# A fused four-block transformer step on one core: other first loads, the rope table as a step of row 0, the gate-bias split at the end of half A, an early table load

## The diff under test

- ORDER is another string throughout: it begins with rows 0, 1 and 2 on ScalarE, where the one before began with rows 2, 0, 1.
- The rope table, and the masks and one-hot matrix that it needs, are no longer made ahead of all steps; the table is a step of row 0 behind its projection and the transpose of its context.
- The gate-bias split, 9 VectorE operations, moves to the end of row 0's half A, just before the mask row; its work area moves from the third slot's buffers to a stretch of the weight ring, and the sync engine waits for it before it loads the memory weights there.
- The constants are loaded on ScalarE's queue ahead of the projection weights; x of rows 1 and 2 is loaded before the positions and the context; the gate bias is loaded after the last weights of half A.
- ScalarE applies one exponential to a column of 128 values at the start, so that its table is loaded then.
- TensorE begins when the constants are there and waits for the masks in the rope-table step.

Of the string only the first line is shown.

```diff
--- before.py
+++ after.py
@@ -91,10 +91,12 @@
             step(f"{m}.t", [f"{m}.mcT"]), step(f"{m}.g", [f"{m}.gate"]), step(f"{m}.f"), step(f"{m}.q"), step(f"{m}.n")]
 
 
+ROPE_TABLE = step("rope.table", ["rope"])
 HALF_A = [
     *norm_steps("in"),
     step("qkv", ["qk", "v"], []),
     step("enc.T", ["encT"]),
+    ROPE_TABLE,
     step("rope.r", [], ["qk", "v"]),
     step("enc.k", ["ckv"]),
     step("rope.T", ["qkT"]),
@@ -129,43 +131,42 @@
     step("w2", ["w2"]),
     *memory_steps("m1"),
 ]
-ROPE_TABLE = step("rope.table", ["rope"])
-
-
-ORDER = ("CAa1B1ba0Aaa00A0ABa0Ab1B0A0Ba2cAa01A1bbBc1b0B1abBbb1ABa2Cc0a1BAcb21cC0C0a0AA0aaA2Ab2bBaa10a02AAC0CAA0cABaa0a"
...
+ORDER = ("01ABa20ba0a1CbAaCaAA100cBBA0ccAccB00a11Aa2A1ac01bba0BbBbBbA1Bb1A0ba0a1aBB1AA0b1Ab0BaaA0b120AaAB0Ba10a0AAb001"
...
 
 
 def listed():
 
 
-    steps = [("A", *s) for s in HALF_A] + [("B", *s) for s in HALF_B]
-    rest = {e: [iter(steps) for _ in range(B)] for e in ("pe", "act", "dve")}
+    def steps(r):
+        return iter([(h, *(s if r == 0 or s != ROPE_TABLE else step("rope.table"))) for h, half in (("A", HALF_A), ("B", HALF_B))
+                     for s in half])
+    rest = {e: [steps(r) for r in range(B)] for e in ("pe", "act", "dve")}
     whose = {chr(ord(c) + r): (e, r) for c, e in (("0", "pe"), ("A", "act"), ("a", "dve")) for r in range(B)}
-    return [(e, 0, "A", *ROPE_TABLE) for e in rest] + [(*whose[c], *next(rest[whose[c][0]][whose[c][1]])) for c in ORDER]
+    return [(*whose[c], *next(rest[whose[c][0]][whose[c][1]])) for c in ORDER]
 
 
 class Plan:
@@ -273,6 +274,7 @@
         causal = sb("causal", [P, P], BF16)
         onesb = sb("onesb", [3, P], BF16)
         minus_half = sb("minus_half", [P, 1])
+        warm = sb("warm", [P, 1])
 
 
         w_ring_1 = sb("w_ring_1", [P, 4096])
@@ -314,8 +316,8 @@
         bank = [ctx.enter_context(nc.psum_tensor(f"bank{k}", [P, 512], F32)) for k in range(8)]
 
 
-        b_gate = slots[2].work_1[0:3, :].rearrange("p (k n) -> p k n", k=2)
-        b_part = slots[2].work_2[0:3, 0:256].bitcast(BF16).rearrange("p (k n) -> p k n", k=2)
+        b_gate = w_ring_3[0:3, 1024:1536].rearrange("p (k n) -> p k n", k=2)
+        b_part = w_ring_3[0:3, 1536:1792].bitcast(BF16).rearrange("p (k n) -> p k n", k=2)
         pos_i = slots[2].work_2[:, 256:384].bitcast(I32)
         pos_f, pos_g = slots[2].on_a[:, 0:T], slots[2].on_a[:, T:2 * T]
 
@@ -368,18 +370,15 @@
                 sp.dma_start(x[:, r, :], t["x"][r]).then_inc(x_loaded[r], 16)
 
             load_x(0)
-            get("const", cst[:], t["constants"])
             get("types", tt_i[:, 0, :], t["types_T"])
             sp.wait_ge(pool_setup, 1)
             get("types", tt_i[0:T - 1, 1, :], t["types_T"][1:T, :])
             get("cols", cols[:].rearrange("p k c -> p (k c)"), t["columns"])
+            load_x(1)
             get("pos", pos_i, t["pos_1xS"][0].partition_broadcast(P))
+            load_x(2)
             get("enc", enc, t["ctx_1024"].rearrange("b t n -> t b n"))
-            load_x(1)
             get("ckv", w_ckv[:], t["L0_xattn_ckv_w"])
-            for k, b in enumerate((1, 3)):
-                get("bias", b_gate[:, k, :], t[f"L{b}_xattn_b_gate"].partition_broadcast(3))
-            load_x(2)
             get("dense", w_dense[:, :, 0:H], chunks(t["L0_xattn_v_dense"]))
             get("dense", w_dense[:, :, H:2 * H], chunks(t["L0_xattn_l_dense"]))
             get("cross", w_cq[:], chunks(t["L0_xattn_cq_w"]))
@@ -394,6 +393,8 @@
                 w = t[f"L0_xattn_{n}_down"]
                 get("down", w_down[:, 0:FFC - 1, e * H:(e + 1) * H], chunks(w[0:(FFC - 1) * P, :]))
                 get("down", w_down[0:FFL, FFC - 1, e * H:(e + 1) * H], w[(FFC - 1) * P:FF, :])
+            for k, b in enumerate((1, 3)):
+                get("bias", b_gate[:, k, :], t[f"L{b}_xattn_b_gate"].partition_broadcast(3))
             get("mask", mm_u8[:], t["mask_BxS2_bk0"].rearrange("b t -> (b t)").unsqueeze(0))
             get("small", gates[:, 0:1], t["L2_xattn_attn_gate"].partition_broadcast(P))
             get("small", gates[:, 1:2], t["L2_xattn_ff_gate"].partition_broadcast(P))
@@ -403,6 +404,7 @@
 
             last = {name: w for w, _, name in walk["pe"]}
             wait_filled(sp, last["enc.T"], "encT")
+            sp.wait_ge(dve_setup, DVE_SETUP)
             for k, b in enumerate((1, 3)):
                 get("m", w_memT[:, k, :], t[f"L{b}_xattn_W_mem"])
                 get("m", w_gateT[:, k], chunks(t[f"L{b}_xattn_W_gate"]))
@@ -475,8 +477,12 @@
         def _(act):
             copy, exp, tanh = ACT.Copy, ACT.Exp, ACT.Tanh
 
+            act.dma_start(cst[:], t["constants"]).then_inc(loaded["const"], 16)
             act.dma_start(w_qkv[:, 0], chunks(t["L0_xattn_v_qkv"])).then_inc(loaded["self"], 16)
             act.dma_start(w_qkv[:, 1], chunks(t["L0_xattn_l_qkv"])).then_inc(loaded["self"], 16)
+
+            act.wait_ge(pool_setup, 3)
+            nc.scalar.activation(warm[:], minus_half[:], exp)
             act.wait_ge(loaded["const"], 16)
 
             def evacuate(w, name, to, of=lambda b: b[:, :], func=copy, **kw):
@@ -667,12 +673,11 @@
             setup(nc.vector.tensor_scalar(tt_f[:], tt_i[:], 1.0, None, ALU.is_equal))
             setup(nc.vector.tensor_tensor(vm_all[:, 0, :], tt_f[:, 0, :], tt_f[:, 1, :], ALU.mult))
             setup(nc.vector.tensor_scalar(vm_all[:, 1, :], vm_all[:, 0, :], -1.0, 1.0, ALU.mult, ALU.add))
-            dve.wait_ge(loaded["const"], 16)
-            nc.vector.tensor_copy(identb[:], ident).then_inc(masks_ready, 1)
-            nc.vector.tensor_copy(causal[:], cst[:, C_CAUSAL:C_CAUSAL + P]).then_inc(masks_ready, 1)
-
             def positions():
 
+                dve.wait_ge(loaded["const"], 16)
+                nc.vector.tensor_copy(identb[:], ident).then_inc(masks_ready, 1)
+                nc.vector.tensor_copy(causal[:], cst[:, C_CAUSAL:C_CAUSAL + P]).then_inc(masks_ready, 1)
                 dve.wait_ge(loaded["pos"], 16)
                 setup(nc.vector.tensor_copy(pos_f, pos_i))
                 setup(nc.vector.tensor_scalar(pos_g, pos_f, 0.0, float(T), ALU.is_lt, ALU.mult))
@@ -691,8 +696,6 @@
                     else:
                         setup(nc.vector.scalar_tensor_tensor(b_parts[:], b_part, mine, b_parts[:], ALU.mult, ALU.add))
                     setup(nc.vector.tensor_tensor(b_gate, b_gate, b_part, ALU.subtract))
-
-            positions()
 
             def attention(w, a, stage, n):
                 half, turn, per, width = ATT[a]
@@ -795,12 +798,13 @@
                     attention(w, what, n[0], int(n[1]))
                 elif what in BLOCKS:
                     memory(w, what, n)
-                elif name == "rope.table":
+                elif name == "enc.T" and w.row == 0:
+                    positions()
+                elif name == "rope.table" and w.row == 0:
                     b = wait_filled(dve, w, "rope")
                     i = nc.vector.tensor_copy(rope[:], b[:, 0:2 * DS])
                     i.then_inc(gone(w, "rope"), 1)
                     wait_evacuated(dve, w, "rope")
-                    bias_parts()
                 elif name == "enc.k":
 
                     dve.wait_ge(sig["v_hi_a"], w.at(2, 2))
@@ -893,6 +897,7 @@
                         .then_inc(gone(w, name), 1)
                     wait_evacuated(dve, w, name)
                 if w.row == 0 and name == "down":
+                    bias_parts()
                     dve.wait_ge(loaded["mask"], 16)
                     nc.vector.tensor_scalar(mrow[:].rearrange("p b t -> p (b t)"), mm_u8[:], -NEG, NEG, ALU.mult, ALU.add)\
                         .then_inc(mrow_ready, 1)
@@ -904,7 +909,7 @@
         def _(pe):
             mm = nc.tensor.matmul
 
-            pe.wait_ge(masks_ready, 2)
+            pe.wait_ge(loaded["const"], 16)
             known = set()
 
             def need(group, n):
@@ -1052,10 +1057,11 @@
                     attention(w, what, n[0], int(n[1]))
                 elif what in BLOCKS:
                     memory(w, what, n)
-                elif name == "rope.table":
+                elif name == "rope.table" and w.row == 0:
                     pe.wait_ge(onehot_ready, 1)
                     product(w, "rope", 2 * DS, [(pos_g, cst[:, C_COS:C_COS + 2 * DS])])
                     pe.wait_ge(pool_setup, POOL_SETUP)
+                    pe.wait_ge(masks_ready, 2)
                 elif name == "enc.T":
                     need("enc", 1)
                     turn(w, "encT", [enc[:, w.row, :]])
```

More of the change, by code:

```diff
@@ new lines @@
+ORDER = ("01ABa20ba0a1CbAaCaAA100cBBA0ccAccB00a11Aa2A1ac01bba0BbBbBbA1Bb1A0ba0a1aBB1AA0b1Ab0BaaA0b120AaAB0Ba10a0AAb001"
+         "AbBaAA0a1Ba11AaCA0bbabaB0AAaaa0200B2ACBBA1ACCa01B1bbbC1cBabbAAb1a2ab10b00A20A2b1BBa2C1a0A1BaBB00BBaa1A00cbbc"
+         "AAC02B11Baa0AAA0bCb12bB0a0aaccAc1ABA00aab2AA0AaC1AAa0Ba2ba0a0C1aAa1b0A0Aa0B20aACbccA1a0aa12ABBb10C22b1A2CcBc"
```

(22 more changed lines are left out.)

## What the kernel has to compute

```python
def reference(x, ctx, pos, types, media_mask, ...):
    # block 0: decoder layer, two experts chosen per token
    vm = (types[:, :-1] == 1) & (types[:, 1:] == 1)      # last token: False
    n = rms_norm(x, ln_in_w)
    q, k, v = split(where(vm, n @ v_qkv, n @ l_qkv))     # 16 heads of 16
    q, k = q * cos[pos] + rotate_half(q) * sin[pos], ... # rope table by position
    a = softmax(causal(q @ k.T / 4)) @ v
    x = x + where(vm, a @ v_dense, a @ l_dense)
    ck, cv = split(ctx @ ckv_w)                          # 16 heads of 8
    x = x + softmax((rms_norm(x) @ cq_w) @ ck.T / sqrt(8)) @ cv @ cdense_w
    n = rms_norm(x, ln_post_attn_w)
    x = x + where(vm, silu(n @ v_gate) * (n @ v_up) @ v_down,
                      silu(n @ l_gate) * (n @ l_up) @ l_down)   # 688 wide
    # blocks 1 and 3: gated memory fusion
    m = ctx @ W_mem.T
    c = softmax(x @ m.T / 16) @ m
    g = sigmoid(concat(x, c) @ W_gate.T + b_gate)
    x = rms_norm(x + g * c, norm_w)
    # block 2, between them: cross attention with gates
    x = x + tanh(attn_gate) * (masked attention, 16 heads of 64, over ctx) @ Wo
    x = x + tanh(ff_gate) * gelu(layernorm(x) @ W1) @ W2
    return x
```

## The kernel as it stood

| what | before |
|---|---|
| median of 3 runs (lowest, highest) | 683.37 us (682.2, 683.85) |
| the profiled execution, its time / its span | 683.43 us / 681.6 us |
| TensorE busy | 618.5 us (91%) |
| VectorE busy | 371.5 us (55%) |
| ScalarE busy | 329.4 us (48%) |
| GpSimd busy | 74.3 us (11%) |
| mean granted clock of TensorE | 0.98 |
| chain that ended last, by engine | PE 76%, ACT 9%, DVE 9%, issue 3%, POOL, SPq and DMA 1% each |

### Profiler output for the unedited kernel

One profiled execution on the slowest core, in us unless ns is written; L12 is line 12 of the kernel. 1 busy time (PEld: TensorE's weight loads), 2 busy tenths in 40 slices (PEclk: granted clock), 3 DMA queues, 4 the chain that ended last, 5 costly groups with the idle time before them and its releaser, 6 DMA issues.

```text
span 681.6 us, 12578 instructions
## 1 busy us (share of the span) xinstructions
PE 618.5 (91%) x4882; PEld 486.4 (71%) x4882; DVE 371.5 (55%) x925; ACT 329.4 (48%) x950; POOL 74.3 (11%) x177
## 2 busy tenths in 40 slices
PE   0797789999988999989899999999999999999995
PEld 0465476687756858558687777888888788787894
DVE  2477566755467574686535265363366354444713
ACT  1265673643367436465523254653463745347432
POOL 1100000000000000000003005001203200141000
PEclk9998799999988999999999999999999999999998
DMA  8700000000000000040100500000000000000000
GB/s 244 272 1 1 0 2 1 1 1 1 1 2 1 1 0 2 0 139 4 61 0 2 185 2 1 2 10 1 1 17 2 1 1 9 9 1 2 2 0 25
DMA packets 12983, 17.19 MB, mean 25 GB/s; under 512 B 1431, under 2 KB 10750, under 8 KB 12798
## 3 DMA queue, kind: packets, MB, share of 16 engines
q1 hardware_dynamic: 12382, 14.82, 6.6%
q10 hardware_dynamic: 544, 1.57, 0.6%
HBM read 15.35 MB, written 1.05 MB: 24 GB/s over the span
## 4 chain that ended last, share of the span: by engine, by line
PE 76%; ACT 9%; DVE 9%; issue 3%; SPq 1%; DMA 1%; POOL 1%; POOLq 0%; ACTq 0%
PE bank L941 27%; PE bank L1102 13%; PE bank L949 11%; PE bank L932 10%; PE bank L1111 6%; ACT pr L515 3%; PE bank L1012 3%; PE bank L976 2%; DVE mx L703 2%; ACT g L525 2%; DVE pT_lo L709 1%; PE bank L983 1%; ACT pT_hi L509 1%; ACT g L484 1%; PE bank L1017 1%
## 5 line engine op out<-in xcount | busy, mean ns | idle before, releaser
L941 PE MATMUL bank<-w_ring,g 128*128 128x256 f32 (+1 forms) x544 | 152.1, 429 | 6.0 <-ACT g L525 2.8
L941 PEld LDWEIGHTS bank<-w_ring,g 128*128 128x128 f32 x544 | 101.3, 192 | 42.2 <-issue 30.8
L515 ACT ACTIVATE pr<-bank,mx 128x128 f32<-128x128 f32 x384 | 108.0, 378 | 40.1 <-DVE mx L703 39.5
L484 ACT ACTIVATE g<-bank 128x256 f32<-128x256 f32 (+2 forms) x136 | 56.1, 428 | 112.6 <-PE bank L949 53.1
L709 DVE TENSOR_TENSOR pT_lo<-bank,pT_hi 128x512 f16<-128x512 f32 x96 | 65.4, 686 | 47.4 <-ACT pT_hi L509 47.0
L1102 PE MATMUL bank<-g,w_ring 128*128 128x128 f32 x768 | 89.0, 276 | 1.4 <-ACT g L525 1.1
L1102 PEld LDWEIGHTS bank<-g,w_ring 128*128 128x128 f32 x768 | 87.1, 192 | 3.6 <-issue 3.1
L932 PE MATMUL bank<-cst,g 128*128 128x128 f32 (+1 forms) x344 | 62.0, 293 | 15.1 <-DVE g L751 7.3
L703 DVE TENSOR_REDUCE mx<-bank 128x4 f32<-128x512 f32 x96 | 63.6, 682 | 21.8 <-PE bank L983 11.9
L446 POOL TENSOR_SCALAR vare<-var 128x1 f32<-128x1 f32 x56 | 11.4, 204 | 556.6 <-ACT g L499 471.6
L932 PE MATMUL bank<-cst,pr 128*128 128x128 f32 x384 | 60.0, 282 | 9.5 <-ACT pr L515 9.3
(11 more groups left out here) (129 smaller groups left out, 833.7 us busy)
## 6 DMA issues: line engine op xcount, KB each, us to landing
w_ring<-in_L_xattn_W SPq DMA_DIRECT2D x2, 1024.0 KB, 8.8
x<-in_x SPq DMA_DIRECT2D x8, 128.0 KB, 4.6
w_ring<-in_L_xattn_W_gate SPq DMA_DIRECT2D x2, 512.0 KB, 4.9
w_ring<-in_L_xattn_Wkv SPq DMA_DIRECT2D x1, 1024.0 KB, 7.9
w_ring<-in_L_xattn_Wq SPq DMA_DIRECT2D x1, 1024.0 KB, 4.9
w_ring<-in_L_xattn_Wo SPq DMA_DIRECT2D x1, 1024.0 KB, 5.5
out<-x SPq DMA_DIRECT2D x8, 128.0 KB, 1.7
w_ring<-in_L_xattn_v_qkv ACTq DMA_DIRECT2D x1, 768.0 KB, 4.6
```

Source lines behind the costliest of these rows:

```text
L484: nc.scalar.activation(to, of(b), func, **kw).then_inc(gone(w, name), 1)
L515: i = nc.scalar.activation(m.pr[:, n % 2, h * P:(h + 1) * P], b[:, h * P:(h + 1) * P], exp, bias=m.mx[:, n % 3, h:h + 1])
L941: i = mm(b[:, 0:width], stationary, moving, start=k == 0, stop=k == len(pairs) - 1)
```

## A guess before measuring

TensorE was taken to bound the kernel, busy 618.5 of 681.6 us. An 8 us earlier start, mostly reaching the end, gave 683.4 - 8 = about 675 us; predicted 675.0 us, range 668.5 to 681.0.

## Timing with the edit

Faster: a run takes 0.59% less time than it did.

The changed kernel takes 678.78 us (median of 5 runs, 677.25 to 679.42) against 683.37 us before. The ratio is 0.9941 with a 95% interval of 0.992 to 0.9962: faster by 0.6%, or 4.6 us, where 8 us were forecast. The profiled execution took 678.95 us, with a span of 677.1 us against 681.6.

What follows compares the result with a forecast made beforehand.

Steps and rivals of the forecast that it cites:

- should hide: VectorE, end of row 0's half A, about half busy: the gate-bias work moved there, 5.4 us, was to cost nothing.
- The start: TensorE's first 20.5 us: first projection at about 14.8 instead of 22.74 us, 8 us earlier, held by ScalarE's new order.
- The weights were there: TensorE's first 120 us: no load among its waits before, so an earlier start was expected to find its weights.
- The early table load: ScalarE at the start: the 1.28 us table load was to be done before any x row lands.
- Most of it reaches the end: TensorE nearly full from 100 to 660 us, so most of the 8 us should reach the end: about 675 us.
- The case against: All engines' orders rewritten: waits or reduced clock give the 8 us back, ending at 685 us; chance of slower 0.07.
- The other half of that case: Another reduced-clock stretch like 60 to 100 us, 0.83 granted there, at most some 7 us, could give the gain back.

## Review

### Why the prediction had the direction right and the size wrong

**The main cause of the 4.6 us, where 8 were forecast.** The change starts TensorE's first projection 9.8 us earlier, and then spends more than half of that by putting the gate-bias split (5.4 us of VectorE) directly ahead of a row scaling that TensorE waits for. TensorE waits 7.38 us there, from 101 to 109 us. With the same nine operations, and the mask row of 0.6 us that stood behind them, put into idle stretches of VectorE between 125 and 158 us and all else as changed, the wait is 1.39 us and the kernel takes 671.25 us instead of 678.78. Of these 7.5 us the shorter wait explains 6.0. The same move with the order of the kernel before took a wait of 4.30 us away and 4.6 us off the time (685.53 to 680.93 us).

**The step that failed: the moved split "should hide".** The forecast took it from VectorE's average, about half busy from 100 to 660 us. That share was right (305.8 of 560 us after the change) and says nothing of one place in the queue. VectorE takes its steps in the listed order, and the step listed next with work in it is the scaling of row 3, which feeds a transpose on TensorE. The kernel before showed this in its timeline: row 0's sum at 113.56 us, row 3's scaling at 115.07, with only the mask row in between. It was through at 115.79 and TensorE used it at 116.80, so there was about 1 us of room; of 5.4 us put there some 4.4 had to land on TensorE, an estimate from these times, and with the split put there in that order TensorE waited 4.30 us. In the new order there is no room: even with nothing put there TensorE waits 1.39 us. The Trainium skill ("DVE: scalar operands, raw-bit mode, write accounting and state across instructions", section "5. Flops that outlive an instruction") says that VectorE's queue is one in-order queue. The trace agrees: the row scaling at 107.97 us starts only when the split and the mask row are through, while its reciprocal root had been ready since 97.7 us.

**The start: 1.8 us too small, and one chain was missing.** The forecast put the first projection at 14.8 us, held by row 2's x, whose squares stand on ScalarE ahead of row 0's transposes. It came at 12.96 us, so the gain at the start was 9.8 us instead of 8. Row 2's x was in use at 11.52 us and not at 13.3, because its load was issued at 6.42 us and not at 8.2: the 7 KB of norm weights ahead of it began 0.6 us earlier, with the constants gone from that queue, and held the queue for 3.43 us where they had held it for 4.62. From issue to use x took 5.1 us, as the forecast said. The forecast does not name the token types. They were used at 9.29 us; row 0's scaling and TensorE's transposes follow them, and the first four transposes end near 11.9 us (an estimate: begun at 10.79, and four took 1.09 us with the split in three parts). ScalarE had read the sums of row 2's squares from 11.84 us on and copied the transposes out at 11.97, so both chains ended together here. With the split in three parts, where the types were used at 8.17 us, ScalarE was through first and waited 0.15 us for the transposes, and the projection began at 11.95 us. The weights were there, as forecast: TensorE's waits of the first 120 us name no load. The early table load (2.16 to 3.44 us) was out of the way as forecast; its share was not measured alone. The Trainium skill gives 1283 ns for such a load ("ScalarE: Activation LUTs", "What ACT_TABLE_LOAD costs"), and the trace agrees with 1.28 us.

**"Most of it reaches the end": right, once the split is away.** With the split spread out, the first projection came 10.8 us earlier (11.95 against 22.74), row 3's scaling 14.2 us earlier than before the change (100.92 against 115.07) and the span ended 12.6 us earlier (669.0 against 681.6). With the split in one piece the lead went from 12.5 us ahead of it to 7.1 us behind it and to 4.5 us at the end. Where the last 2.6 us went was not taken apart.

**The case against: a worse interleave ending at 685 us.** It did not happen to the new order, but it is what happens without it. The changed kernel with the order of the kernel before takes 685.5 us, 0.3% slower than before the change. There the scaling of row 1 stands on VectorE behind the rope table, which now waits for row 0's projection, so the lead of 6.7 us at the first projection is 3.6 us at the second; ahead of the split it is 4.6 us, and behind it row 3's scaling is 0.9 us late. The new order is worth 6.8 us with the split in one piece (685.5 to 678.8) and 9.7 us with it in three parts (680.9 to 671.3). The other half of that case, a stretch at a reduced clock such as 60 to 100 us, did not get worse: 0.91 was granted there after the change and 0.83 before. The prediction took the order as a risk only, and did not see that moving the rope table needs another one.

### What to carry to other kernels

Before moving work to an engine that is "half busy", look in the timeline at what stands next on that engine's queue and who waits for it; ahead of such a step the moved work costs its length less the room that the step has, however idle the engine is on average (here the split and the mask row, 6.0 us together, cost 6.0 us where there was no room, and the split alone, 5.4 us, cost 4.3 where there was about 1). A step that cannot be hidden whole may be hidden in parts: three pieces of under 2 us each fitted into idle stretches of 3 us and, with the mask row moved too, gave 7.5 us back. And a change of the listed steps and the order that lists them belong together: the same moves gave -0.6% with the new order and +0.3% with the old one.

### What the runs showed of the hardware

- Two loads of 4 KB were among the last things that the first projection waited for. The token types, issued by 1.96 us, were used at 9.29 us in the changed kernel and at 8.17 to 8.28 us in the four others, while row 0's 128 KB of x, issued at 0.72 us, were in use at 3.71. The Trainium skill ("DMA: Bandwidth & Descriptors", "Why a DMA increments its semaphore by 16 and not by 1") says that a transfer over 127 partitions goes to a single DMA engine, and the second of the two loads of types has 127; no run here tried it with 128, so that this is the reason is not shown.
- In the hole TensorE's granted clock was 0.98 from 101.4 to 105.0 us, 0.50 from 105.0 to 108.7 us, all without a matmul, still 0.55 from 108.7 to 112.0 us with TensorE busy again, and 1.00 from there to 125 us. With the split in three parts and a wait of 1.39 us at that place it was 0.74 from 104 to 110 us, with TensorE busy throughout. So a dip of the clock stands at this place in both.
- With the split put back to the start, TensorE's granted clock was 0.50, the lower of its two levels (1.2 GHz), for 17.1 us (27.5 to 44.6 us) behind two waits of 1.6 us; TensorE was busy for 16.0 of these 17.1 us. This is the slowest of that kernel's four executions, and the others had a higher mean clock; that the waits brought the drop about is not shown.
